# Both input-gate products ahead of both cell sums on DVE, in the halved steps of a recurrence behind attention

## The chip, the cores and the metric

The kernel runs on the eight cores of one Trainium2 chip. Each core takes one image of the batch with all weights, and no core talks to another. The metric is the device time in microseconds of the slowest core, and a kernel's time is the median over its runs.

## The reference

One metaformer layer on x of shape (8, 64, 64, 256), that is 4096 tokens of 256 channels for each core. First comes softmax attention over the 4096 tokens in 32 dimensions, added to x. Its result is normalised per token, and a recurrence with gates runs over the tokens in order; its hidden states are added to the tokens. Cut to what matters here:

```
def step(carry, xs):
    h, c = carry
    xi_t, xf_t, xg_t, xo_t = xs
    i_t = sigmoid(xi_t + h @ V_i)
    g_t = tanh(xg_t + h @ V_c)
    o_t = sigmoid(xo_t + h @ V_o)
    c_new = h * c + i_t * g_t
    h_new = o_t * tanh(c_new)
    return ((h_new, c_new), h_new)
```

The cell takes h * c where others take f * c, so the forget gate is not used.

## The kernel before, in words

**Tiling.** The 4096 tokens are cut into 64 segments of 64 tokens (SEGS, L), and all segments run side by side as 64 columns. Each starts 48 steps early to warm up (WARM), so there are 112 steps (STEPS). The 256 channels of a state lie as two halves of 128 partitions each (KC = 2): half 0 and half 1. A state tile is 128x(2x64); one half is 128x64.

**Stages.** Steps 0 to 57 (KEPT = 58) run inside the attention loop, between its matmuls and exponentials. Steps 58 to 61 run behind the attention with whole tiles. Steps 62 to 111 (FREE = 62), fifty in all, are the "halved" steps, which the change touches: every elementwise operation between the gates and the new state is taken once for each half. Each engine's queue is written out by hand in program order; semaphores of the set `first` belong to half 0 (and to what is not halved) and those of `second` to half 1.

**One halved step**, engine by engine:
- PE adds the state's part to the gates' sums (`halved_products`): 16 products of h_hi (8 with half 0 of the state, then 8 with half 1), 4 products of h_lo half 0, then 4 of h_lo half 1, of which the second releases the gates of half 0 (`first.ig_ready`) and the fourth those of half 1. All of these have L1132 in the profile. Then come 12 products for the output gate (`output_products`, L1154), in some steps two transposes of finished states (`turn_hidden`, L1169), and then products of the tokens with U for a later tile (`input_products`, L1095): 20 of them in even steps, 22 in odd ones, of which the last 14 wait for the tanh of the output gate. The last two steps, 110 and 111, have no such input products. Each product splits into high and low fp16 parts, hence the names h_hi, h_lo, V_hi, V_lo.
- ACT takes tanh of the gates of half 0 and of half 1 (t_ig, `gates_half`, L880), of the output gate for both halves (t_o, L890), and of the cell of half 0 and of half 1 (t_c, `tanh_half`, L885).
- DVE takes the input-gate product i_g (L636), the cell sum two_c = i_g + hc (L640), then h_hi and h_all for each half (`high_half`, L644 and L645), both h_lo (`low_half`, L649), both hc (`kept_half`, L652), and in some steps y_out, the output of a tile (L681).
- POOL has no work by then, and SP stores the outputs.

Steps 62 to 70 have a transpose each; from 71 on only the even steps do.

The cell sum of a half waits for two things: for `i_g_ready` of its half, which DVE's own product sends when it is written, and for `hc_ready`, from DVE's own hc of the step before.

Of the kernel before, what the change touches and what calls it, by code (L numbers as in the profile page):

```python
# [7 lines left out]
def metaformer_layer(nc, x, Wq, bq, Wk, bk, Wv, bv, Wo, bo,  # L8
# [20 lines left out]
    SEGS = 64  # L29
# [40 lines left out]
    with ctx:  # L70
# [293 lines left out]
        def _(dve):  # L364
# [268 lines left out]
            def cell_half(k, sig, count):  # L633
                part = slice(k * SEGS, (k + 1) * SEGS)
                dve.wait_ge(sig.ig_act, count)
                V.scalar_tensor_tensor(i_g[:, part], t_ig[:, part], 1.0, t_ig[:, S + k * SEGS:S + (k + 1) * SEGS],  # L636
                                       ALU.add, ALU.mult).then_inc(sig.i_g_ready, 1)
                dve.wait_ge(sig.i_g_ready, count)
                dve.wait_ge(sig.hc_ready, count)
                V.tensor_tensor(two_c[:, k, :], i_g[:, part], hc[:, k, :], ALU.add).then_inc(sig.c_ready, 1)  # L640

            def high_half(k, sig, count, two_h):
                dve.wait_ge(sig.c_act, count)
                V.scalar_tensor_tensor(h_hi[:, k, :], t_o[:, k, :], 1.0, t_c[:, k, :], ALU.add, ALU.mult).then_inc(sig.h_hi_ready, 1)  # L644
                V.scalar_tensor_tensor(two_h[:, k, :], t_o[:, k, :], 1.0, t_c[:, k, :], ALU.add, ALU.mult).then_inc(sig.h_ready, 1)  # L645

            def low_half(k, sig, count, two_h):
                dve.wait_ge(sig.h_ready, count)
                V.tensor_tensor(h_lo[:, k, :], two_h[:, k, :], h_hi[:, k, :], ALU.subtract).then_inc(sig.h_lo_ready, 1)  # L649

            def kept_half(k, sig, two_h):
                V.scalar_tensor_tensor(hc[:, k, :], two_h[:, k, :], 0.5, two_c[:, k, :], ALU.mult, ALU.mult).then_inc(sig.hc_ready, 1)  # L652

            def halved_step(n):
                two_h = h_all[:, :, n % L, :]
                pair = ((0, first, n + 1), (1, second, n - FREE + 1))
                for k, sig, count in pair:
                    cell_half(k, sig, count)
                for k, sig, count in pair:
                    high_half(k, sig, count, two_h)  # L660
                for k, sig, count in pair:
                    low_half(k, sig, count, two_h)
                for k, sig, count in pair:
                    kept_half(k, sig, two_h)
# [50 lines left out]
            for n in range(KEPT, STEPS):  # L715
                if n >= FREE:
                    halved_step(n)
                else:
                    cell_state(first, n)
                    first_hidden(n)  # L720
                if n == FREE - 1:
                    dve.wait_ge(first.hc_ready, FREE + 1)
                    for state_ready in (second.hc_ready, second.h_lo_ready, second.h_hi_ready):
                        dve.sem_inc(state_ready, 1)
                if n == KEPT:
                    attended(TILES - 1)
                    token_stats(TILES - 1)
                for o in outputs_after(n):
                    output(o, o)
                if n == KEPT + 2:  # L730
                    token_low(TILES - 1)
# [605 lines left out]
```

## Time and profile before

| what | value |
|---|---|
| median of 3 runs | 657.65 us (657.35 to 658.76) |
| the profiled execution's own time | 658.81 us |
| its span on the slowest core (core 5) | 656.9 us |
| spans of the eight cores | 651.4 to 656.9 us |
| mean granted TensorE clock, core 5 | 0.959 |

All terms below are from core 5. The fifty halved steps of that core lie between 525 and 650 us of the span. "Start" and the column behind it are in microseconds; a matmul's listed duration overlaps that of its neighbours, so PE's pace is read from starts. The 2-decimal starts are good to 0.01 us.

### The profile page before, as it was taken

To read this page: it belongs to the slowest core of one execution; us is meant where nothing else is said; L and a number is where in the kernel's file an instruction comes from. 1 tells how busy PE (TensorE), PEld (TensorE's weight loads), DVE (VectorE), ACT (ScalarE), POOL (GpSimd) and SP (SyncE) were. 2 spreads that over 40 slices of the span, in tenths; PEclk is the share of its full clock that TensorE was granted. 3 is DMA by queue.
4 is the path that set the end of the run, shared out by engine and by line. 5 is a ranking of instruction groups with operands and counts; after the bars stand their busy time and mean duration, and the time that the engine had idled before them with its cause. 6 is when DMAs were issued, how large, how long until landed. Compare 5 with 4: busy or idle time off the path is not lost.

```text
span 656.9 us, 25339 instructions; the slowest of 8 cores (651.4 to 656.9 us)
## 1 busy us (share of the span) xinstructions
PE 547.6 (83%) x10325; PEld 464.0 (71%) x10325; DVE 536.0 (82%) x1834; ACT 451.4 (69%) x1187; POOL 367.8 (56%) x418
## 2 busy tenths in 40 slices
PE   0588456789888988988898889888987899999994
PEld 0465134577777777777777777776776799999993
DVE  2788687688888888888888888888884689888886
ACT  1599265778887888788878887888788344444442
POOL 2288355777887788778877887787778000000000
PEclk9999665999999999999999999999999899999998
DMA  7900000000000000000000000000000021111111
GB/s 155 216 7 2 0 1 1 1 2 2 3 2 2 2 4 2 2 2 2 3 2 2 2 2 4 2 2 2 3 2 3 10 51 43 32 31 28 32 32 26
DMA packets 12808, 11.98 MB, mean 18 GB/s; under 512 B 2705, under 2 KB 12690, under 8 KB 12690
## 3 DMA queue, kind: packets, MB, share of 16 engines
q1 hardware_dynamic: 12258, 10.33, 7.0%
q8 instruction: 82, 1.34, 0.9%
q14 instruction: 36, 0.29, 0.2%
q10 hardware_dynamic: 432, 0.02, 0.0%
HBM read 6.15 MB, written 4.19 MB: 16 GB/s over the span
## 4 chain that ended last, share of the span: by engine, by line
PE 56%; ACT 23%; DVE 9%; issue 6%; POOL 1%; DVEq 0%; ACTq 0%; POOLq 0%
PE bank L1095 19%; ACT probs L850 8%; ACT probs_hi L848 7%; PE bank L1031 7%; PE bank L1116 6%; PE bank L1132 6%; PE bank L1016 6%; PE bank L1154 4%; PE bank L1042 3%; DVE chunk_max L513 3%; ACT g_n L827 2%; PE bank L1044 2%; ACT t_o L890 1%; ACT t_ig L875 1%; PE bank L1169 1%
## 5 line engine op out<-in xcount | busy, mean ns | idle before, releaser
L350 POOL TENSOR_TENSOR probs_lo<-probs,probs_hi 128x512 f16<-128x512 f32 x256 | 291.8, 1164 | 62.5 <-ACT probs L850 62.2
L513 DVE TENSOR_REDUCE chunk_max<-bank 128x1 f32<-128x512 f32 x256 | 175.4, 685 | 30.7 <-PE bank L1016 28.1
L848 ACT ACTIVATE probs_hi<-bank 128x512 f16<-128x512 f32 x256 | 161.8, 632 | 13.8 <-PE bank L1031 12.9
L850 ACT ACTIVATE probs<-bank 128x512 f32<-128x512 f32 x256 | 163.8, 640 | 0.0
L1031 PE MATMUL bank<-queries,keys 128*128 128x128 f16 x1024 | 103.9, 226 | 35.5 <-ACT probs L850 34.3
L1095 PE MATMUL bank<-l_hi,U_lo 128*128 128x128 f16 x672 | 131.4, 219 | 0.0
L1095 PE MATMUL bank<-l_lo,U_hi 128*128 128x128 f16 x672 | 130.0, 219 | 0.0
L1095 PE MATMUL bank<-l_hi,U_hi 128*128 128x128 f16 x672 | 129.9, 219 | 0.0
L1016 PE MATMUL bank<-keys,queries 128*128 128x512 f16 x256 | 102.8, 401 | 18.3 <-DVE chunk_max L513 17.7
L1031 PEld LDWEIGHTS bank<-queries,keys 128*128 128x128 f16 x1024 | 67.0, 101 | 56.4 <-ACT probs L850 53.2
L1042 PE MATMUL bank<-vals,probs_hi 128*128 128x66 f16 x1024 | 95.2, 194 | 13.4 <-POOL probs_lo L350 12.9
L1044 PE MATMUL bank<-vals,probs_lo 128*128 128x33 f16 x1024 | 91.1, 181 | 0.0
L1042 PEld LDWEIGHTS bank<-vals,probs_hi 128*128 128x128 f16 x1024 | 73.9, 99 | 23.4 <-POOL probs_lo L350 23.3
L1044 PEld LDWEIGHTS bank<-vals,probs_lo 128*128 128x128 f16 x1024 | 70.2, 97 | 12.1 <-issue 3.7
L1095 PE MATMUL bank<-ones,bias_parts 128*128 128x128 f16 x336 | 73.7, 219 | 0.6 <-DVE hc L631 0.6
L1095 PEld LDWEIGHTS bank<-l_hi,U_hi 128*128 128x128 f16 x672 | 65.7, 98 | 3.5 <-issue 0.2
L1095 PEld LDWEIGHTS bank<-l_hi,U_lo 128*128 128x128 f16 x672 | 65.7, 98 | 0.0
L1095 PEld LDWEIGHTS bank<-l_lo,U_hi 128*128 128x128 f16 x672 | 65.7, 98 | 0.0
L880 ACT ACTIVATE t_ig<-bank 128x128 f32<-128x128 f32 x100 | 22.3, 276 | 51.1 <-PE bank L1132 51.1
L612 DVE SCALAR_TENSOR_TENSOR bank<-t_ig 128x128 f32<-128x128 f32 x58 | 31.7, 546 | 28.6 <-ACT t_ig L875 28.6
L1154 PE MATMUL bank<-h_lo,V_hi 128*128 128x64 f16 x448 | 51.3, 193 | 0.0
L1154 PE MATMUL bank<-h_hi,V_hi 128*128 128x64 f16 x448 | 51.3, 193 | 0.0
(200 smaller groups left out, 1465.7 us busy)
## 6 DMA issues: line engine op xcount, KB each, us to landing
x_all<-in_x_dram SPq DMA_DIRECT2D x16, 256.0 KB, 8.3
out_dram<-y_out SPq DMA_DIRECT2D x64, 64.0 KB, 2.1
V_raw<-in_L_ffn_V_i_dram SPq DMA_DIRECT2D x1, 256.0 KB, 7.7
U_raw<-in_L_ffn_U_i_dram SPq DMA_DIRECT2D x1, 256.0 KB, 7.7
V_raw<-in_L_ffn_V_c_dram SPq DMA_DIRECT2D x1, 256.0 KB, 6.8
U_raw<-in_L_ffn_U_c_dram SPq DMA_DIRECT2D x1, 256.0 KB, 7.0
V_raw<-in_L_ffn_V_o_dram SPq DMA_DIRECT2D x1, 256.0 KB, 5.7
U_raw<-in_L_ffn_U_o_dram SPq DMA_DIRECT2D x1, 256.0 KB, 6.0
```

Source lines behind the costliest of these rows:

```text
L350: pool.tensor_tensor(probs_lo[:, k % PARTS, :], probs[:, k % FULL, :], probs_hi[:, k % PARTS, :], ALU.subtract).then_inc(low_done, 1)
L513: V.tensor_reduce(chunk_max[:, c:c + 1], (peak_ps if u else first_peak_ps)[:, :], AX.X, ALU.max).then_inc(peak_read, 1)
L848: A.activation(probs_hi[:, k % PARTS, :], score_ps[k % 2][:, :], ACT.Exp, bias=LN_SHIFT, scale=score_scale)
L850: A.activation(probs[:, k % FULL, :], score_ps[k % 2][:, :], ACT.Exp, bias=LN_SHIFT, scale=score_scale).then_inc(exp_done, 1)
L1016: E.matmul((peak_ps if u else first_peak_ps)[:, :], queries[:, u * P:(u + 1) * P], keys[:, c * CH:(c + 1) * CH], start=True, stop=True).th ...
L1031: last = E.matmul(score_ps[c % 2][:, j * P:(j + 1) * P], keys[:, c * CH + j * P:c * CH + (j + 1) * P], queries[:, u * P:(u + 1) * P], star ...
L1042: E.matmul(mix_ps[:, 0:2 * VW], probs_hi[:, k % PARTS, part], vals[:, t, :], start=t == 0, stop=False, skip_group_check=True)
L1044: last = E.matmul(mix_ps[:, 0:VW], probs_lo[:, k % PARTS, part], vals[:, t, 0:VW], start=False, stop=t == TILES - 1, skip_group_check=True)
L1095: E.matmul(area, a, b, start=k in (0, IG) or halved and k == PRODUCTS, stop=False, skip_group_check=True)
L1116: return E.matmul(gate_area(m, j)[:, n % PER, :], w[:, c, j * P:(j + 1) * P], h[:, c, :], start=False, stop=False, skip_group_check=True)
L1132: return E.matmul(half_area(m, j)[:, n % PER, :], w[:, c, j * P:(j + 1) * P], h[:, c, :], start=False, stop=False, skip_group_check=True)
L1154: return E.matmul(gate_area(m, j)[:, n % PER, :], w[:, c, j * P:(j + 1) * P], h[:, c, :], start=False, stop=False, skip_group_check=True)
```

## The change

`cell_half` did the product and the sum of one half. Now it does the product alone, a new function `sum_half` does the sum, and `halved_step` calls the one for both halves and then the other for both. Operations, operands, waits and releases are the same.

```
             def cell_half(k, sig, count):
                 part = slice(k * SEGS, (k + 1) * SEGS)
                 dve.wait_ge(sig.ig_act, count)
                 V.scalar_tensor_tensor(i_g[:, part], t_ig[:, part], 1.0, t_ig[:, S + k * SEGS:S + (k + 1) * SEGS],
                                        ALU.add, ALU.mult).then_inc(sig.i_g_ready, 1)
+
+            def sum_half(k, sig, count):
+                part = slice(k * SEGS, (k + 1) * SEGS)
                 dve.wait_ge(sig.i_g_ready, count)
                 dve.wait_ge(sig.hc_ready, count)
                 V.tensor_tensor(two_c[:, k, :], i_g[:, part], hc[:, k, :], ALU.add).then_inc(sig.c_ready, 1)
...
                 for k, sig, count in pair:
                     cell_half(k, sig, count)
+                for k, sig, count in pair:
+                    sum_half(k, sig, count)
                 for k, sig, count in pair:
                     high_half(k, sig, count, two_h)
```

DVE's queue in one halved step of before, from the input-gate product of half 0 to the end of the state's high parts (a name in brackets is the semaphore waited for; `first_` is half 0, `second_` half 1):

```order
L636 SCALAR_TENSOR_TENSOR i_g<-t_ig 128x64 [waits first_ig_act]
L640 TENSOR_TENSOR two_c<-i_g,hc 128x64 [waits first_hc_ready,first_i_g_ready]
L636 SCALAR_TENSOR_TENSOR i_g<-t_ig 128x64 [waits second_ig_act]
L640 TENSOR_TENSOR two_c<-i_g,hc 128x64 [waits second_hc_ready,second_i_g_ready]
L644 SCALAR_TENSOR_TENSOR h_hi<-t_o,t_c 128x64 [waits first_c_act]
L645 SCALAR_TENSOR_TENSOR h_all<-t_o,t_c 128x64
L644 SCALAR_TENSOR_TENSOR h_hi<-t_o,t_c 128x64 [waits second_c_act]
L645 SCALAR_TENSOR_TENSOR h_all<-t_o,t_c 128x64
```

The same place in the changed kernel (its lines are 3 or 5 higher from the sums on):

```order
L636 SCALAR_TENSOR_TENSOR i_g<-t_ig 128x64 [waits first_ig_act]
L636 SCALAR_TENSOR_TENSOR i_g<-t_ig 128x64 [waits second_ig_act]
L643 TENSOR_TENSOR two_c<-i_g,hc 128x64 [waits first_hc_ready,first_i_g_ready]
L643 TENSOR_TENSOR two_c<-i_g,hc 128x64 [waits second_hc_ready,second_i_g_ready]
L647 SCALAR_TENSOR_TENSOR h_hi<-t_o,t_c 128x64 [waits first_c_act]
L648 SCALAR_TENSOR_TENSOR h_all<-t_o,t_c 128x64
L647 SCALAR_TENSOR_TENSOR h_hi<-t_o,t_c 128x64 [waits second_c_act]
L648 SCALAR_TENSOR_TENSOR h_all<-t_o,t_c 128x64
```

The sum of half 0 and the product of half 1 have changed places, so the sum of half 0 now also stands behind the wait for `second_ig_act`. What ACT has in its queue for one halved step, in before as in the changed kernel:

```order
L880 ACTIVATE t_ig<-bank 128x2x64 [waits first_ig_ready]
L880 ACTIVATE t_ig<-bank 128x2x64 [waits second_ig_ready]
L890 ACTIVATE t_o<-bank 128x128 [waits first_o_ready]
L885 ACTIVATE t_c<-two_c 128x64 [waits first_c_ready]
L885 ACTIVATE t_c<-two_c 128x64 [waits second_c_ready]
```

Nothing moves on ACT; its two tanh of the cell wait for DVE's two sums.

## Rows read from the trace of the kernel before

**Rows 1.** The page: busy time of the engines, and the chain's shares.
```profile
PE 547.6 (83%) x10325; PEld 464.0 (71%) x10325; DVE 536.0 (82%) x1834; ACT 451.4 (69%) x1187; POOL 367.8 (56%) x418
...
PE 56%; ACT 23%; DVE 9%; issue 6%; POOL 1%; DVEq 0%; ACTq 0%; POOLq 0%
```

**Rows 2.** Busy time by stretch: PE, PEld, DVE, ACT, POOL, then granted clock, DMA share, GB/s.
```profile
529.50:592.00 62.50, 62.50 (x1475) 61.48 (x1473) 55.84 (x320) 30.16 (x126) 0.00 (x0) 1.00 0.15 38
```

**Rows 3.** Who waited for whom, 540 to 650 us: total us, times, longest.
```profile
ACT t_ig L880 <- PE bank L1132: 43.6, 44, 1.1
```

**Rows 4.** The chain that ended last, 595 to 610 us: start, us, what.
```profile
600.65 1.12 PE bank L1095 x20
601.77 0.75 PE bank L1132 x24
...
602.87 1.32 PE bank L1095 x22
604.20 0.80 PE bank L1132 x24
...
606.71 0.75 PE bank L1132 x24
```

**Rows 5.** The same view, 528 to 548 us, an odd step with transposes.
```profile
543.76 1.23 PE bank L1095 x22
544.99 0.70 PE bank L1132 x24
```

**Rows 6.** DVE in the even step at 600 us: start, us, instruction.
```profile
600.34 0.22 DVE L636 SCALAR_TENSOR_TENSOR i_g<-t_ig 128x64 f32<-128x64 f32 x1 [0.37 <-ACT t_ig L880]
600.60 0.23 DVE L640 TENSOR_TENSOR two_c<-i_g,hc 128x64 f32<-128x64 f32 x1
600.74 0.22 DVE L636 SCALAR_TENSOR_TENSOR i_g<-t_ig 128x64 f32<-128x64 f32 x1
601.00 0.22 DVE L640 TENSOR_TENSOR two_c<-i_g,hc 128x64 f32<-128x64 f32 x1
601.15 0.23 DVE L644 SCALAR_TENSOR_TENSOR h_hi<-t_o,t_c 128x64 f16<-128x64 f32 x1
601.29 0.22 DVE L645 SCALAR_TENSOR_TENSOR h_all<-t_o,t_c 128x64 f32<-128x64 f32 x1
601.54 0.22 DVE L644 SCALAR_TENSOR_TENSOR h_hi<-t_o,t_c 128x64 f16<-128x64 f32 x1
601.68 0.22 DVE L645 SCALAR_TENSOR_TENSOR h_all<-t_o,t_c 128x64 f32<-128x64 f32 x1
601.82 0.35 DVE L649 TENSOR_TENSOR h_lo<-h_all,h_hi 128x64 f16<-128x64 f32 x2
...
601.96 0.22 DVE L649 TENSOR_TENSOR h_lo<-h_all,h_hi 128x64 f16<-128x64 f32 x1
```

**Rows 7.** ACT in the same step; the second row is the second of the first two.
```profile
600.03 0.45 ACT L880 ACTIVATE t_ig<-bank 128x128 f32<-128x128 f32 x2 [0.99 <-PE bank L1132]
...
600.20 0.27 ACT L880 ACTIVATE t_ig<-bank 128x128 f32<-128x128 f32 x1
...
600.86 0.26 ACT L885 ACTIVATE t_c<-two_c 128x64 f32<-128x64 f32 x1
...
601.25 0.26 ACT L885 ACTIVATE t_c<-two_c 128x64 f32<-128x64 f32 x1
```

**Rows 8.** PE in the same step: first products of h_hi, and of h_lo.
```profile
601.61 0.19 PE L1132 MATMUL bank<-h_hi,V_lo 128*128 128x64 f16 x1
...
602.09 0.29 PE L1132 MATMUL bank<-h_lo,V_hi 128*128 128x64 f16 x4
```

**Rows 9.** Step 62, where both sums were done early: ACT and DVE.
```profile
526.30 0.39 ACT L885 ACTIVATE t_c<-two_c 128x64 f32<-128x64 f32 x2
...
526.59 0.23 DVE L644 SCALAR_TENSOR_TENSOR h_hi<-t_o,t_c 128x64 f16<-128x64 f32 x1 [0.46 <-ACT t_c L885]
...
527.27 0.22 DVE L649 TENSOR_TENSOR h_lo<-h_all,h_hi 128x64 f16<-128x64 f32 x1
```

More of the change, by code:

```diff
@@ L637, in cell_half, with sum_half @@
                                        ALU.add, ALU.mult).then_inc(sig.i_g_ready, 1)
+            def sum_half(k, sig, count):
+                part = slice(k * SEGS, (k + 1) * SEGS)
                 dve.wait_ge(sig.i_g_ready, count)
@@ L658, in halved_step @@
                     cell_half(k, sig, count)
+                for k, sig, count in pair:
+                    sum_half(k, sig, count)
                 for k, sig, count in pair:
```

## The prediction, made before the changed kernel was run

> **What bounds the kernel now.** I read the page first for who is busy: PE 83%, DVE 82%, and a chain that is 56% PE [rows 1]. These shares are means over stages, and the change touches only the fifty halved steps between 525 and 650 us. There the view by stretch shows PE busy throughout at the full granted clock of 1.00 (2.4 GHz), DVE busy 55.84 of 62.50 us, ACT half idle, POOL without work [rows 2]. So two engines are near full, and which one sets the pace must be read inside a step.
>
> The view of waits has one large entry: ACT's gates wait for PE's state products, 44 times in 110 us, 43.6 us in total, 0.99 us each time [rows 3, 7]. That is the loop of the recurrence: products, gates, DVE, ACT, DVE, products. It says nothing yet of what makes the products end when they do.
>
> The chain of waits answers that, if one looks at the length of equal pieces. The chain runs through PE all the time, but the same 24 state products take 0.75 us in the even step and 0.80 us in the odd one [rows 4], and only 0.70 us in an odd step with transposes in front [rows 5]. The reader is to see that 0.70 us is PE's own pace for them, and that 0.05 us (even) and 0.10 us (odd) are short stops in which PE waits for DVE's pieces of the state. The rest of the extra in the odd step (22 input products take 1.32 us against 1.23) is the wait for the tanh of the output gate, which hangs on PE's own products and ACT alone; the change does not touch it. Two steps take 606.71 - 601.77 = 4.94 us, 2.47 us each [rows 4].
>
> What PE waits for is the last piece of the state, h_lo of half 1. DVE starts it at 601.96 [rows 6]. Back from there: the run h_hi 1, h_all 1, h_lo 0, h_lo 1 goes from 601.54 at about 0.14 us a piece, with no stop. h_hi 1 itself starts at 601.54 although DVE could have gone on at 601.29 + 0.14 = 601.43; it waited for the tanh of cell 1 (601.25 + 0.26 = 601.51, plus 0.03 us for the signal) [rows 6, 7]. That tanh waited for the sum of half 1 (601.00 + 0.22 + 0.03 = 601.25). So the chain of a step is: gates 0, product 0, sum 0, product 1, sum 1, tanh 1, h_hi 1, ..., h_lo 1, PE.
>
> **The change, part by part.** No instruction is added or removed, no transfer and no other queue is touched; two DVE instructions swap places. Two intervals in [rows 6] price the swap. From a product to the sum that reads it, 0.26 us (600.34 to 600.60, and 600.74 to 601.00): the product's 0.22 and about 0.03 for its signal. From a DVE instruction to the next that need not wait for it, 0.14 us (600.60 to 600.74, 601.15 to 601.29). Before, the four instructions cost 0.26 + 0.14 + 0.26; the first 0.26 leaves DVE idle for about 0.12 us, which product 1 could fill.
>
> The new times, for the even step at 600 us:
> - Product 0 as before, 600.34.
> - Product 1 waits for the gates of half 1: 600.20 + 0.27 [rows 7] + 0.03 = 600.51 with rounding. It is 0.03 us later than DVE's pace would allow (600.48), and 0.23 us earlier than before.
> - Sum 0 stands behind it: 600.51 + 0.14 = 600.65, **0.05 us later** than before. The pace from a product to an unrelated sum does not occur in the trace. Its bounds are 0.14 (neighbours that don't wait) and 0.26 (neighbours that do) [rows 6]. I take 0.14, since nothing here waits: product 0 is written by 600.34 + 0.26 = 600.60.
> - Sum 1 is the later of 600.65 + 0.14 = 600.79 and 600.51 + 0.26 = 600.77: 600.79, **0.21 us earlier**.
> - Tanh 0 moves from 600.86 to 600.90 or 600.91, h_hi 0 from 601.15 to about 601.20. This is what the edit costs.
> - Tanh 1 could start at 600.79 + 0.25 = 601.04, but ACT's own pace for these two is 0.39 - 0.25 = 0.14 to 0.15 us [rows 9], so 601.05; it ends at 601.31, and h_hi 1 could start at 601.34. Now DVE is the one that is late: h_hi 0 and h_all 0 occupy it until 601.20 + 0.28 = 601.48.
> - From there DVE runs without a stop. Step 62 shows such a run, since both its tanh came early: from h_hi 0 to h_lo 1 it takes 527.27 - 526.59 = 0.68 us [rows 9]. So h_lo 1 starts at 601.20 + 0.68 = 601.88 instead of 601.96: **0.08 us earlier**, of the 0.21 that sum 1 gained. The rest of the gain ends in DVE's own queue.
>
> Is the cost on h_hi 0 covered? It is written at 601.20 + 0.23 = 601.43 and reaches PE about 0.05 us later (h_lo 0: 601.82 + 0.22 against PE's 602.09 [rows 6, 8]), at 601.48. PE is in its input products until 601.61 [rows 8]. The cover is 0.13 us; without it the 0.05 us would fall on the half-0 products, and only if half 1 did not come later still.
>
> How much of 0.08 us can PE use? In an even step only the 0.05 us of stops, then PE itself is late: from the products of one step to those of the next it has no gap left. In an odd step up to 0.10, so the whole 0.08. By steps:
> - 62 has its sums done long before the output gate, 63, 65, 67 and 69 have no stop on PE (the 0.70 of [rows 5] is one of them): 0.
> - 64 to 108, even: 23 steps at 0.05 = 1.15 us.
> - 71 to 109, odd: 20 at 0.08, and 110 and 111, which have no input products, at 0.08: 22 at 0.08 = 1.76 us.
>
> Sum 2.9 us. Against the profiled execution's own 658.81 us that is 655.9. That execution lies 1.2 us above the median of the runs; the saving is the same for each core, so from 657.65 the time becomes **654.75 us**, 0.44% less. A measurement of this kernel can tell about 0.2%, 1.3 us, from no change.
>
> **The rule that speaks against it.** In the trace a neighbour that need not wait follows at 0.14 us and one that waits for the result at 0.26 [rows 6]. The Trainium skill, VectorE: DVE Perf Modes, "The DRAIN you can't avoid", says that the next Vector instruction does not start until the pipe has emptied, and that chaining without semaphores saves nothing, as the semaphore costs nothing extra. By that rule the swap would save nothing on DVE and only delay sum 0; that is rival C below. The 0.14 against 0.22 us of duration in this trace speaks against it for these small tiles.
>
> **Rivals.**
> - **A, the forecast** as worked out: 654.75.
> - **B, no change: the stops on PE are not DVE's.** Then the 0.05 and 0.10 us would belong to the switch from h_hi to h_lo, or PE would lose the gain elsewhere in its full queue. For it: PE is busy all the time [rows 2], the chain never leaves it. Against it: 0.70 us for the same 24 products [rows 5]. Time 657.65, or 656.5 if only the even steps' 1.15 us came.
> - **C, slower: the sum behind the product takes 0.26 us whoever it reads.** The interval would belong to the pair of kinds (a scalar_tensor_tensor, then a tensor_tensor). Then sum 0 starts at 600.51 + 0.26 = 600.77, 0.17 later; h_hi 0 at 601.32, h_lo 1 at 601.32 + 0.68 = 602.00, 0.04 us later than before, in the 45 steps in which PE waits for it: +1.8 us, 659.45. Against it: h_all to h_lo is the same pair of kinds, its wait long satisfied, and takes 0.14 (601.68 to 601.82 [rows 6]). It decides from 0.22 us on, where the 0.08 is used up.
> - **D, partly: the pace is between**, 0.18 to 0.21 us, and 0.01 to 0.04 us a step remain: 45 steps, 0.5 to 1.8 us, 655.9 to 657.2.
>
> **How the numbers follow.** A 0.78, B 0.09, C 0.06, D 0.07. A's own range: at most PE gets all its stops back (23 x 0.05 + 22 x 0.10 = 3.35 us, 654.3); at least 0.06 us a step if the pace is 0.16 (23 x 0.05 + 22 x 0.06 = 2.5 us, 655.2); with the spread of a median of these runs 653.9 to 655.6. The range to give reaches on to B and D: 653.9 to 656.8. Faster by over 0.2%: A and part of D, 0.81. Within 0.2%: most of B and D, 0.13. Slower: C, 0.06.
>
> **What would show it.** In the changed kernel: DVE's four instructions at about 0.00, 0.17, 0.31, 0.45 us from product 0 (before 0.00, 0.26, 0.40, 0.66); the tanh of the two cells back to back, as one piece of about 0.40 us instead of 0.65; h_hi 0 to h_lo 1 in 0.68 us instead of 0.81; 24 state products at 0.70 us in even steps and 0.71 to 0.73 in odd ones; two steps in 4.81 us instead of 4.94. Wrong would be: an interval from product 1 to sum 0 well over 0.14, a stop of PE before the first h_hi product in an even step, or state products that still take 0.75 and 0.80 with DVE's pieces earlier.

## The result, and the profile after

The changed kernel takes 0.9963 of the time before (95% interval 0.9948 to 0.9978), which is 2.4 us of 658 us (1.4 to 3.4). The medians are 655.95 us over eight executions of it and 658.12 us over eight of the kernel before. One of its eight (691.47 us) had four cores at a lower granted clock; the ratio leaves it out, the median does not (655.65 us without it).

The profiled execution took 655.07 us, its slowest core (now core 3) a span of 653.2 us. The page of after, busy time and chain, against [rows 1], and the view by stretch against [rows 2]:

```profile
PE 545.6 (84%) x10325; PEld 461.4 (71%) x10325; DVE 528.0 (81%) x1834; ACT 445.9 (68%) x1187; POOL 367.9 (56%) x418
...
PE 57%; ACT 22%; DVE 9%; issue 6%; POOL 1%; DVEq 0%; ACTq 0%; POOLq 0%
```

```profile
529.50:592.00 62.50, 62.50 (x1511) 61.38 (x1508) 52.99 (x327) 28.09 (x130) 0.00 (x0) 1.00 0.15 38
```

In the same 62.5 us PE starts 1511 products instead of 1475, 2.4% more, at the same clock; the page's shares hardly move, since the change lies in a fifth of the span.

How long the fifty halved steps take can be read from one row: the first and the last start of the gates' tanh. Of before (core 5) and of after (core 3):

```profile
L880 ACT ACTIVATE t_ig<-bank x100: 272/277/281, 524.9 to 647.1; 128x128 f32<-128x128 f32 x100
```

```profile
L885 ACT ACTIVATE t_ig<-bank x100: 271/275/280, 524.7 to 644.0; 128x128 f32<-128x128 f32 x100
```

122.2 us have become 119.3, 2.9 us less; taken core by core the stretch is 2.7 to 3.1 us shorter on all eight. From one start of this tanh to the next, on core 0, the steps 64, 66, 68 and all from 70 on took 2.47 us to within 0.01 before. Now the even ones take 2.42 (110 takes 2.39), and the odd ones from 71 on 2.39. Steps 62 (3.20) and 63, 65, 67 and 69 (2.53 each) did not change. The rest of the 3.7 us between the two profiled spans lies ahead of and behind this stretch, on different cores.

Now one even step of after. The chain of waits first, 597 to 607 us, against [rows 4] (start, us, what):

```profile
599.88 0.70 PE bank L1137 x24
...
600.93 1.32 PE bank L1100 x22
602.25 0.71 PE bank L1137 x24
...
603.57 1.12 PE bank L1100 x20
604.69 0.70 PE bank L1137 x24
```

The 24 state products take 0.70 us in even steps (0.75 before) and 0.71 in odd ones (0.80). Two steps take 604.69 - 599.88 = 4.81 us instead of 4.94.

DVE in the even step at 603 us, against [rows 6]; the row behind a "..." is the second of the pair above it, or of the last pair:

```profile
603.26 0.39 DVE L636 SCALAR_TENSOR_TENSOR i_g<-t_ig 128x64 f32<-128x64 f32 x2 [0.37 <-ACT t_ig L885]
603.57 0.35 DVE L643 TENSOR_TENSOR two_c<-i_g,hc 128x64 f32<-128x64 f32 x2
604.11 0.22 DVE L647 SCALAR_TENSOR_TENSOR h_hi<-t_o,t_c 128x64 f16<-128x64 f32 x1 [0.18 <-ACT t_c L890]
604.25 0.22 DVE L648 SCALAR_TENSOR_TENSOR h_all<-t_o,t_c 128x64 f32<-128x64 f32 x1
604.38 0.22 DVE L647 SCALAR_TENSOR_TENSOR h_hi<-t_o,t_c 128x64 f16<-128x64 f32 x1
604.52 0.22 DVE L648 SCALAR_TENSOR_TENSOR h_all<-t_o,t_c 128x64 f32<-128x64 f32 x1
604.65 0.35 DVE L652 TENSOR_TENSOR h_lo<-h_all,h_hi 128x64 f16<-128x64 f32 x2
...
603.42 0.23 DVE L636 SCALAR_TENSOR_TENSOR i_g<-t_ig 128x64 f32<-128x64 f32 x1
...
603.70 0.22 DVE L643 TENSOR_TENSOR two_c<-i_g,hc 128x64 f32<-128x64 f32 x1
...
604.79 0.22 DVE L652 TENSOR_TENSOR h_lo<-h_all,h_hi 128x64 f16<-128x64 f32 x1
```

ACT in the same step, against [rows 7]:

```profile
602.95 0.45 ACT L885 ACTIVATE t_ig<-bank 128x128 f32<-128x128 f32 x2 [1.11 <-PE bank L1137]
603.36 0.28 ACT L895 ACTIVATE t_o<-bank 128x128 f32<-128x128 f32 x1
603.82 0.40 ACT L890 ACTIVATE t_c<-two_c 128x64 f32<-128x64 f32 x2 [0.18 <-DVE two_c L643]
```

The four DVE instructions start 0.00, 0.16, 0.31 and 0.44 us from the first (before 0.00, 0.26, 0.40, 0.66). The two tanh of the cell, apart before, are one piece of 0.40 us. DVE then waits 0.18 us once, for the first tanh, and runs h_hi 0 to h_lo 1 in 604.79 - 604.11 = 0.68 us without a stop (before 0.81). From the gates of half 0 to the start of h_lo 1 it is 1.84 us instead of 1.93.

### The profile page after: what moved, and what is told of

Its sections match the earlier page's. It is cut to its first block, busy times and chain, and to the rows that moved or that the text cites. A ratio compares the mean times of both kernels' runs of the same rounds, so it can differ in the third digit from the quotient of the medians.

```text
span 653.2 us, 25339 instructions; the slowest of 8 cores (650.4 to 653.2 us)
## 1 busy us (share of the span) xinstructions
PE 545.6 (84%) x10325; PEld 461.4 (71%) x10325; DVE 528.0 (81%) x1834; ACT 445.9 (68%) x1187; POOL 367.9 (56%) x418
## 4 chain that ended last, share of the span: by engine, by line
PE 57%; ACT 22%; DVE 9%; issue 6%; POOL 1%; DVEq 0%; ACTq 0%; POOLq 0%
PE bank L1100 19%; ACT probs L855 8%; ACT probs_hi L853 7%; PE bank L1036 7%; PE bank L1121 6%; PE bank L1021 6%; PE bank L1137 5%; PE bank L1159 4%; PE bank L1047 3%; DVE chunk_max L513 3%; PE bank L1049 2%; ACT t_ig L880 1%; ACT g_n L832 1%; ACT t_o L895 1%; PE bank L986 1%
```

## The experiments

All ratios are to the kernel before, over runs on the same chip. The length of the halved steps is read as above, on core 0 (before: 524.8 to 647.0, 122.2 us; changed kernel: 119.3). The rows of this section are of core 0 too, whose granted clock in these steps was 1.00.

| kernel | halved steps, us | ratio (95% interval) |
|---|---|---|
| new order in odd steps only | 120.5 | 0.9971 (0.9956 to 0.9987) |
| new order in even steps only | 120.9 | 0.9986 (0.9969 to 1.0002) |
| old order with a filler | 123.1 | 1.0022 (1.0005 to 1.0040) |
| the same, stream moved by four | 122.2 | 0.9996 (0.9980 to 1.0013) |
| new order with the filler | 121.3 | 0.9981 (0.9968 to 0.9995) |
| new order, one product moved | 118.7 | 0.9957 (0.9941 to 0.9972) |
| old order, one product moved | 122.2 | 0.9996 (0.9982 to 1.0011) |
| new order, both h_hi first | 119.4 | 0.9956 (0.9939 to 0.9974) |

**New order in odd or in even steps only.** Does each step's gain stand by itself, and is it larger in the odd ones?

```
-                for k, sig, count in pair:
-                    cell_half(k, sig, count)
-                for k, sig, count in pair:
-                    sum_half(k, sig, count)
+                if n % 2 == 1:      # 0 in the other kernel
+                    for k, sig, count in pair:
+                        cell_half(k, sig, count)
+                    for k, sig, count in pair:
+                        sum_half(k, sig, count)
+                else:
+                    for k, sig, count in pair:
+                        cell_half(k, sig, count)
+                        sum_half(k, sig, count)
```

> The new order stands in the odd halved steps alone. Theory (DVE frees 0.08 us a step, PE's stops cap it): a step as the odd ones take 2.39 us, the even ones 2.47 as before; 21 odd steps (71 to 109 and 111) at 0.08 give 1.7 us, ratio to before 0.9974. Rival (the gain comes from PE alone, or each step's gain needs the other's): odd and even steps change by the same amount, or neither.

> The new order stands in the even halved steps alone. Theory: DVE is 0.08 us ahead there too, but PE has only 0.05 us of stops: even steps 2.42 us, odd ones 2.47; 23 steps at 0.05 and step 110 at 0.08 give 1.2 us, ratio 0.9981. Rival (the gain is DVE's wherever it is made): even steps 2.39 us, 1.9 us in all.

The chain with the new order in odd steps only (an even step, then an odd one):

```profile
600.98 0.75 PE bank L1142 x24
...
602.08 1.32 PE bank L1105 x22
603.41 0.71 PE bank L1142 x24
```

And with it in even steps only:

```profile
598.28 0.70 PE bank L1142 x24
...
599.33 1.32 PE bank L1105 x22
600.66 0.79 PE bank L1142 x24
```

Only the step with the new order loses its stop, and the other keeps it. The halved steps are 1.7 and 1.3 us shorter (forecast 1.7 and 1.2). Together that is 3.0 us, against 2.9 for the whole change. The intervals of the ratio agree with both, though that of the even steps reaches past 1, so that by the whole kernel's time alone this version cannot be told from the kernel before.

**A filler between product and sum.** Was the time behind product 0 really idle on DVE, and is it used up now?

```
                 for k, sig, count in pair:
                     cell_half(k, sig, count)
+                    if k == 0:
+                        V.tensor_copy(bn_seen[:, :], W_by[:, :])
                     sum_half(k, sig, count)
```

> The old order with one more DVE instruction of 128x1 between the product of half 0 and the sum of half 0; such a copy keeps the next one waiting 0.07 us elsewhere in the trace. Theory (the 0.26 us from product to sum holds 0.12 us of idle DVE): it is free, the sum still starts 0.26 us behind the product, steps 2.47 us, time as before. Rival (waiting for its own result occupies DVE): 0.07 us more in each of the 45 steps in which PE waits for DVE, 3.1 us slower.

In the kernel with the new order it stands between the two loops.

> The new order with the same filler between the product of half 1 and the sum of half 0, where nothing is idle now. Theory: the sums and all behind them come 0.07 us later than in the changed kernel; of 0.08 us of gain 0.01 is left, steps 2.46 us, 0.5 us faster than before, 2.4 us slower than the changed kernel. Rival (the filler is hidden here as well): 2.9 us faster than before.

DVE in the old order with the filler, a usual step (549 us) and one of the late ones (546 us):

```profile
549.29 0.23 DVE L636 SCALAR_TENSOR_TENSOR i_g<-t_ig 128x64 f32<-128x64 f32 x1 [0.36 <-ACT t_ig L886]
549.44 0.14 DVE L663 COPY bn_seen<-W_by 128x1 f32<-128x1 f32 x1
549.55 0.23 DVE L643 TENSOR_TENSOR two_c<-i_g,hc 128x64 f32<-128x64 f32 x1
...
546.65 0.23 DVE L636 SCALAR_TENSOR_TENSOR i_g<-t_ig 128x64 f32<-128x64 f32 x1
546.79 0.15 DVE L663 COPY bn_seen<-W_by 128x1 f32<-128x1 f32 x1
547.09 0.23 DVE L643 TENSOR_TENSOR two_c<-i_g,hc 128x64 f32<-128x64 f32 x1
```

In the usual step the sum starts 0.26 us behind its product, filler or not: free, as forecast. But the time was expected unchanged and was 0.2% longer, and the halved steps took 0.9 us more. The row at 547.09 shows why: in this step the sum starts 0.44 us behind its product, 0.18 late, and the trace shows nothing that releases it. By the starts of the gates' tanh, five steps eight apart (71, 79, 87, 95 and 103) take 2.64 to 2.66 us and all others from 70 on 2.47 to within 0.01. The rival, that waiting for its own result occupies DVE, asked for 3.1 us and falls: the usual step has not grown.

With the new order the filler is not free:

```profile
602.18 0.39 DVE L636 SCALAR_TENSOR_TENSOR i_g<-t_ig 128x64 f32<-128x64 f32 x2
602.49 0.15 DVE L662 COPY bn_seen<-W_by 128x1 f32<-128x1 f32 x1
602.55 0.35 DVE L643 TENSOR_TENSOR two_c<-i_g,hc 128x64 f32<-128x64 f32 x2
```

Sum 0 starts 602.55 - 602.18 = 0.37 us behind product 0 instead of 0.31, and 2.0 of the 2.9 us are lost. I had expected 2.4: the copy costs 0.06 us rather than 0.07, and 0.02 us a step are left rather than 0.01. Even and odd steps both take 2.45 us, so here both wait for DVE, and no step is late by its place as in the old order. The rival, that it hides here too, falls.

**The stream moved by four instructions.** Tiny DVE instructions at the start of the program change nothing but the place of the later ones in DVE's stream.

```
+            for r in range(4):
+                V.memset(pads[:, r:r + 1], 0.0)
             stats(0)
             projection_peaks()
```

> The old order with the filler, as in filler_old, and four tiny DVE instructions at the very start of the program, which move every later DVE instruction by four places in its stream. In filler_old one step in eight took 0.17 us longer, on every core, the sum of half 0 starting late without a wait that the trace shows; all others kept 2.47. Theory (a boundary of the instruction stream, a fixed number of instructions apart, fell between the filler and the sum): the boundary now falls where DVE is idle, no step behind 71 takes over 2.48 us, and the halved steps take 122.0 us as before, against 122.9. Rival (the late step belongs to the filler itself, a DMA issue or y_out): it stays, every eighth step.

```profile
L889 ACT ACTIVATE t_ig<-bank x100: 271/275/280, 522.9 to 645.1; 128x128 f32<-128x128 f32 x100
```

The late steps are gone: every step from 70 on takes 2.46 or 2.47 us, the halved steps 122.2 us as before without a filler, and the ratio is 0.9996. So the 0.9 us belonged to a place in the stream and not to the filler's own work. The gain of the change itself is not of this kind: neither the kernel before nor the changed one has such a late step. That the place is a boundary at which the stream is fetched fits the even spacing, but the trace does not show the fetch to DVE, so this part is argued and not shown.

**One input product moved from even to odd steps.** Do even steps now hang on PE, and did they before?

```
-                    inputs_ig(t + 1, range(0, EARLY))
+                    inputs_ig(t + 1, range(0, EARLY - (t >= 36)))
...
-                    inputs_ig(t + 1, range(EARLY, IG))
+                    inputs_ig(t + 1, range(EARLY - (t >= 36), IG))
```

> The new order; besides, from step 72 on PE takes 19 instead of 20 input products in an even step and one more in the odd step behind it. Theory (with the new order even steps are bound by PE, odd ones by DVE): one product is 0.056 us, so PE could do an even step in 2.36 us; it then waits for DVE and the step takes 2.39 instead of 2.42. The odd step hides its extra product in the 0.09 us in which PE waits for the output gate: 2.39 as before. 19 steps at 0.028 give 0.5 us below the changed kernel, 3.4 us below before, ratio 0.9948. Rival (both kinds of step are bound by DVE, or PE's total counts): even and odd steps stay, time as the changed kernel.

> The old order with the same product moved from even to odd steps. Theory: in the old order PE waits for DVE in even steps, so one product less only makes the wait longer: steps stay at 2.47 us, time as before. Rival (PE's work sets an even step anyway): even steps 0.056 us shorter, 1.1 us in all.

The chain with the new order and the product moved, an even step, an odd one and the next even one:

```profile
599.15 1.06 PE bank L1100 x19
600.21 0.73 PE bank L1137 x24
...
601.29 1.32 PE bank L1100 x23
602.62 0.71 PE bank L1137 x24
...
603.93 1.06 PE bank L1100 x19
```

With the old order and the product moved:

```profile
597.59 1.06 PE bank L1095 x19
598.65 0.80 PE bank L1132 x24
```

With the new order the even step gives up 0.06 us of input products and gets back 0.03 as a wait (0.73): it was bound by PE, and is now bound by DVE. The odd step takes 23 products in the 1.32 us in which it took 22, since the extra one fills the wait for the output gate. Two steps take 603.93 - 599.15 = 4.78 us, and the halved ones 118.7 us, 0.6 less than the changed kernel. With the old order the whole 0.05 us turns into more waiting (0.80 for 0.75), and nothing is gained. This version is the shortest of all by its halved steps, while its ratio of 0.9957 cannot be told from the changed kernel's 0.9963.

**Both h_hi ahead of both h_all.** Is it the arrival of h_hi 1 or of h_lo 1 that sets the step?

```
                 for k, sig, count in pair:
                     high_half(k, sig, count, two_h)      # now h_hi alone
+                for k, sig, count in pair:
+                    full_half(k, sig, two_h)             # h_all
```

> The new order, and besides DVE takes h_hi of both halves before h_all of both. PE then gets h_hi of half 1 about 0.11 us earlier, and h_lo of both at the same time as in the changed kernel. Theory (the step hangs on h_lo of half 1, the sixth of six DVE instructions in a row): even steps 2.42, odd 2.39 us, time as the changed kernel within 0.2 us. Rival (the gain came from h_hi of half 1 being earlier at PE): odd steps get shorter again, to 2.37 us or less.

DVE in an even step of it, and the chain around that step:

```profile
603.30 0.37 DVE L647 SCALAR_TENSOR_TENSOR h_hi<-t_o,t_c 128x64 f16<-128x64 f32 x2 [0.19 <-ACT t_c L894]
603.59 0.35 DVE L650 SCALAR_TENSOR_TENSOR h_all<-t_o,t_c 128x64 f32<-128x64 f32 x2
603.86 0.35 DVE L654 TENSOR_TENSOR h_lo<-h_all,h_hi 128x64 f16<-128x64 f32 x2
```

```profile
601.43 0.72 PE bank L1141 x24
...
603.87 0.70 PE bank L1141 x24
```

h_hi 1 comes 0.13 us sooner behind h_hi 0, and h_lo 0 starts 0.56 us behind it (0.54 in the changed kernel). The odd step's products take 0.72 us against 0.71, the halved steps 119.4 against 119.3. PE gains nothing from the earlier h_hi 1, so its arrival does not set the step. What is left is h_lo, at the end of the six instructions; no run moved h_lo 1 by itself. That the step follows these later pieces fits the run of the new order with the filler, where all of them came 0.06 us later and the odd steps took 0.06 us more.

## Why the prediction was right

The forecast was 654.75 us from 657.65, 2.9 us less; measured is 2.4 (1.4 to 3.4), inside the stated range at 655.95. The median of before over eight executions, 658.12 us, lies 0.5 us above the one over three from which the forecast started, so the two levels are not quite comparable. Where the change acts, the size is the forecast one, 2.9 us, and by steps as well: 0.05 us in the even ones, 0.08 in the odd ones from 71 on and in 110, nothing in the odd ones before. (The 2.9 us are read up to the gates of step 111; what that step itself gains comes behind them.)

- **What bounds it.** Right: the pieces of 0.75 and 0.80 against 0.70 were stops of PE for DVE. They vanish with the change, and in one kind of step alone when only that kind is changed.
- **0.12 us of idle DVE behind product 0.** Right: a filler fits in without moving the sum.
- **The pace from product 1 to sum 0.** This was the term without a row. Taken as 0.14 us, between 0.14 and 0.26; measured 0.15 (603.42 to 603.57). The choice of 0.14 rested on neighbours that need not wait, and proved right but for 0.01.
- **The Trainium skill's rule** on the DRAIN (VectorE: DVE Perf Modes, "The DRAIN you can't avoid") made rival C. Behind a product that it does not read the sum starts after 0.15 us, not 0.26, and the product's own duration is 0.23 us, so for these 128x64 operations the trace differs from the rule as the prediction used it, and the measurement decides. The same section of the Trainium skill adds that a next operation that is not held starts earlier, and with that the trace agrees. Rival C is out, and D with it.
- **Sum 0 0.05 us late, sum 1 0.21 early.** By distance from product 0: 0.31 against the forecast 0.31 (before 0.26), and 0.44 against 0.45 (before 0.66).
- **Most of sum 1's gain ends in DVE's own queue.** Right: h_hi 1 is not held up by its tanh any more, but follows h_all 0 at 0.13 us, and h_lo 1 is 0.09 us earlier from the gates (1.84 against 1.93), where 0.08 was forecast. The last experiment shows that moving h_hi 1 further forward brings nothing.
- **PE caps the even step at 0.05 us.** Right: the products take 0.70 in an even step, and one product less there brings another 0.03 a step.
- **The small misses.** In the experiments: the filler with the new order left 0.9 us of gain, not 0.5, since 0.02 us a step remain. And the price of an added instruction was forecast from its slot alone; what it does to the place of the later ones in the stream was not thought of, and that cost 0.9 us in the old order.
- **Rival B, no change.** It was wrong for the reason given, the 0.70 us piece in another step.

What stays open: the ratio of the whole kernel gives 2.4 us with 1.0 us of uncertainty on either side, so that it confirms the 2.9 us of the stretch but does not measure it.

## What to carry to other kernels

Where a product and the sum that reads it follow each other on one engine, and a second, unrelated pair is at hand, interleave them: the wait for the engine's own result can be an idle slot (here 0.12 us behind a product of 128x64). The first sum comes later by this (here 0.05 us), so check that its delay is covered. Count the gain only up to the next limit in each kind of step, and find that limit by comparing equal pieces of the chain (the same 24 products at 0.70, 0.75 and 0.80 us), as an engine that is "busy throughout" can still be waiting. When one kind of step is then bound by the other engine, look for work that can move into a wait of its neighbour.

## What the runs showed of the hardware that was not expected

- An instruction of 128x1 added to each step made one step in eight 0.17 us longer, on all cores, with no releaser in the trace; four more instructions at the very start of the program removed it. A small edit can so cost time by what it does to the places in an engine's stream, here 0.9 us of 123.
